# Experts' first loads moved into the small attention's block, empty blocks removed, and alternating row halves in layer 3's maxima

**Profile.** How to read it: one execution, slowest core, us unless ns; L and a number is a source line. 1 busy time by engine, 2 the same in 40 slices (tenths; PEclk the granted TensorE clock), 3 DMA queues, 4 the chain that set the end, 5 groups by cost and what they waited for, 6 DMA issues and landing times. The chain is left out here.

```text
span 3171.6 us, 76646 instructions
## 1 busy us (share of the span) xinstructions
PE 2683.0 (85%) x32393; PEld 2114.9 (67%) x32394; DVE 2200.4 (69%) x3880; ACT 1917.2 (60%) x2968; POOL 1218.9 (38%) x1347
## 2 busy tenths in 40 slices
PE   6999999965899999983676734999999999999995
PEld 5777777744677777762335733788888888888874
DVE  6888788744777778762426755677777777777772
ACT  3777777741577777772105702677777777777762
POOL 2777777730577777770114302111111111111110
PEclk7999999985899999996788755999999999999997
DMA  2000000010000000005586411000000000000002
GB/s 114 25 13 25 25 25 13 13 50 23 24 14 25 25 25 19 19 2 214 204 353 191 134 73 35 2 13 14 14 13 14 13 14 13 13 14 13 2 2 87
DMA packets 33101, 152.72 MB, mean 48 GB/s; under 512 B 3328, under 2 KB 3584, under 8 KB 27392
## 3 DMA queue, kind: packets, MB, share of 16 engines
q1 hardware_dynamic: 30720, 141.63, 12.2%
q0 software_dynamic: 2048, 6.29, 0.5%
HBM read 147.78 MB, written 0.13 MB: 47 GB/s over the span
## 5 line engine op out<-in xcount | busy, mean ns | idle before, releaser
L1136 DVE TENSOR_TENSOR l3x_plo<-l3x_p,l3x_phi 128x512 f16<-128x512 f32 x392 | 290.2, 740 | 120.5 <-ACT l3x_phi L997 115.4
L889 POOL TENSOR_TENSOR l3x_negated<-l3x_shift,l3x_maxima 128x4 f32<-128x4 f32 x56 | 32.9, 587 | 698.9 <-DVE l3x_maxima L1122 698.9
L996 ACT ACTIVATE l3x_p<-psum,l3x_unscale 128x512 f32<-128x512 f32 x392 | 269.3, 687 | 41.3 <-PE psum L1291 38.2
L410 ACT ACTIVATE l0x_p<-psum 128x1024 f32<-128x1024 f32 x196 | 201.3, 1027 | 132.1 <-PE psum L668 99.1
L410 ACT ACTIVATE l1x_p<-psum 128x1024 f32<-128x1024 f32 x196 | 201.3, 1027 | 131.3 <-PE psum L668 98.4
L314 POOL TENSOR_TENSOR l0x_plo<-l0x_p,l0x_phi 128x1024 f16<-128x1024 f32 x98 | 222.1, 2267 | 147.3 <-ACT l0x_phi L411 147.2
L314 POOL TENSOR_TENSOR l1x_plo<-l1x_p,l1x_phi 128x1024 f16<-128x1024 f32 x98 | 221.9, 2264 | 147.1 <-ACT l1x_phi L411 147.0
L997 ACT ACTIVATE l3x_phi<-psum,l3x_unscale 128x512 f16<-128x512 f32 x392 | 267.3, 682 | 0.0
L506 DVE TENSOR_REDUCE l0x_maxima<-psum 128x1 f32<-128x448 f32 x448 | 248.5, 617 | 13.8 <-DVE l0x_vrest L495 7.3
L506 DVE TENSOR_REDUCE l1x_maxima<-psum 128x1 f32<-128x448 f32 x448 | 248.3, 617 | 12.6 <-DVE l1x_vrest L495 0.9
L1118 DVE TENSOR_REDUCE l3x_maxima<-psum 128x1 f32<-128x448 f32 x448 | 256.5, 614 | 0.0
(11 more groups left out here) (828 smaller groups left out, 9696.9 us busy)
## 6 DMA issues: line engine op xcount, KB each, us to landing
experts_up<-w_up SPq DMA_DIRECT2D x32, 1024.0 KB, 18.3
experts_down<-w_down SPq DMA_DIRECT2D x32, 512.0 KB, 22.3
l0x_ctx<-ctxT SPq DMA_DIRECT2D x14, 896.0 KB, 4.6
l1x_ctx<-ctxT SPq DMA_DIRECT2D x14, 896.0 KB, 4.6
l2x_ctx<-ctxT SPq DMA_DIRECT2D x28, 448.0 KB, 4.1
l2x_ctx<-ctx SPq DMA_DIRECT2D x28, 448.0 KB, 3.9
l3x_ctx<-ctxT SPq DMA_DIRECT2D x14, 896.0 KB, 4.5
l3f_w<-mlps SPq DMA_DIRECT2D x3, 2180.0 KB, 8.5
```

The source lines that it names most:

```text
L410: nc.scalar.activation(p32[:, u], src, ACT.Exp)
L996: nc.scalar.activation(shape(p32[:, at % 2]), src, ACT.Exp, scale=unscale[:, g:g + 1])
L1136: nc.vector.tensor_tensor(plo[:, at % 2], p32[:, at % 2], phi[:, at % 2], ALU.subtract).then_inc(plo_ready, 1)
```

**Old kernel.**

| | before |
|---|---|
| median of 3 runs | 3167.58 us |
| the profiled execution's own time | 3173.51 us |
| its span | 3171.6 us |
| TensorE matmul busy | 2683.0 us (85%) |
| VectorE busy | 2200.4 us (69%) |
| ScalarE busy | 1917.2 us (60%) |
| GpSimd busy | 1218.9 us (38%) |
| granted TensorE clock, mean | 0.913 |

**Reference program.**

```python
x = x + _L0_xattn_ref(_layernorm(x, axis=-1), ctx_1024, ...)   # 16 heads of 16
x = x + _L0_attn_ref(_layernorm(x, axis=-1), ...)
x = x + _L0_ffn_ref(_layernorm(x, axis=-1), ...)
x = x + _L1_xattn_ref(...); x = x + _L1_attn_ref(...)
x = x + _L1_ffn_ref(...)      # a router over 32 experts, two per row, and 16 small adaptive experts
x = x + _L2_xattn_ref(...); x = x + _L2_attn_ref(...); x = x + _L2_ffn_ref(...)
x = x + _L3_xattn_ref(...); x = x + _L3_attn_ref(...); x = x + _L3_ffn_ref(...)

def _L3_xattn_ref(x, context, Wq, Wk, Wv, Wo):                 # 16 heads of 64
    q = (x @ Wq).reshape(B, L, H, DH).transpose(0, 2, 1, 3)
    k = (context @ Wk).reshape(B, R, H, DH).transpose(0, 2, 1, 3)
    v = (context @ Wv).reshape(B, R, H, DH).transpose(0, 2, 1, 3)
    attn = jax.nn.softmax(jnp.einsum('bhld,bhrd->bhlr', q, k) * SCALE, axis=-1)
    return jnp.einsum('bhlr,bhrd->bhld', attn, v).transpose(0, 2, 1, 3).reshape(B, L, INNER) @ Wo
```

**Modification.** The loads of the first experts, and of layer 1's and 3's weights, are issued by the sync engine inside the block of the preceding small attention; layer 2's weights are issued inside the block of layer 1's experts, ahead of their further loads. The blocks that held them and those that held only waits are gone, and the engines wait for the weights at their first use. The 8 maxima of layer 3's step take the order head 0, head 1, head 0, head 1, then 2, 3, 2, 3, so that two neighbours use different row halves.

```diff
@@ Core
+        self.behind_small_attention, self.behind_router = None, None
+        self.cross_in = self.weights_in = None
+        self.loaded = 0
@@ narrow_attention, wide_attention and layer 2's cross-attention, first use of the weights (scalar and tensor)
+            act.wait_ge(core.cross_in, core.loaded)
...
+            pe.wait_ge(core.cross_in, core.loaded)
@@ wide_attention
+    def top_head(n):
+
+        return n // 4 * 2 + n % 2, n // 2 % 2
@@ wide_attention, vector
-                nc.vector.tensor_reduce(maxima[:, st // groups % 2, st % groups, n // 2, n % 2:n % 2 + 1],
+                h, blk = top_head(n)
+                nc.vector.tensor_reduce(maxima[:, st // groups % 2, st % groups, h, blk:blk + 1],
@@ wide_attention, tensor
-                g, h, blk = st % groups, n // 2, n % 2
+                g, (h, blk) = st % groups, top_head(n)
@@ the small attentions of layers 0, 1 and 2
+        @block.sync
+        def _(sp):
+            core.behind_small_attention(sp)
...
+            pe.wait_ge(core.weights_in, core.loaded)
@@ first_experts
-    with nc.Block() as block:
-        @block.sync
-        def _(sp):
-            for e in range(AHEAD_EXPERTS):
-                sp.dma_start(up[:, e], core.dram["w_up"][e]).then_inc(up_in[e], 16)
-                sp.dma_start(down[:, e], core.dram["w_down"][e]).then_inc(down_in[e], 16)
     return held
+
+def load_first_experts(core, sp):
+
+    up, down, up_in, down_in = core.experts
+    for e in range(AHEAD_EXPERTS):
+        sp.dma_start(up[:, e], core.dram["w_up"][e]).then_inc(up_in[e], 16)
+        sp.dma_start(down[:, e], core.dram["w_down"][e]).then_inc(down_in[e], 16)
@@ l1_ffn, sync
+            core.behind_router(sp)
             ups(2)
@@ program
+        def place(layer):
+            held = ExitStack()
+            return held, held.enter_context(nc.sbuf_tensor(f"weights{layer}", ...))
+        def load(sp, layer, w):
+            at = cross_columns(layer)
+            sp.dma_start(w[:, 0:at], dram[f"w{layer}"][:, 0:at]).then_inc(cross_in, 16)
+            if layer:
+                load_rest(sp, layer, w)
...
+        held, core.w = place(0)
         with nc.Block() as block:
             @block.sync
             def _(sp):
                 sp.dma_start(core.x[:], dram["x"]).then_inc(x_in, 16)
                 sp.dma_start(core.const[:], dram["const"]).then_inc(const_in, 16)
-        held, core.w = load(0)
+                load(sp, 0, core.w)
+                sp.wait_ge(x_in, 16)
+                sp.wait_ge(const_in, 16)
         for layer in range(4):
             core.layer = f"w{layer}"
-            with nc.Block() as block:
-                @block.sync
-                def _(sp):
-                    if layer == 0:
-                        sp.wait_ge(x_in, 16)
-                        sp.wait_ge(const_in, 16)
-                    sp.wait_ge(cross_in, 16 * (layer + 1))
+            core.loaded = 16 * (layer + 1)
             for n, sub in enumerate(LAYERS[layer]):
                 sub(core)
                 if n == 0:
-                    with nc.Block() as block:
-                        @block.sync
-                        def _(sp):
-                            sp.wait_ge(weights_in, 16 * (layer + 1))
                     if layer < 3:
-                        next_held, next_w = load(layer + 1)
+                        next_held, next_w = place(layer + 1)
                     if layer == 1:
                         experts_held = first_experts(core)
+                        core.behind_small_attention = lambda sp: load_first_experts(core, sp)
+                        core.behind_router = lambda sp: load(sp, 2, next_w)
+                    elif layer < 3:
+                        core.behind_small_attention = lambda sp: load(sp, layer + 1, next_w)
```

More of the change, by code:

```diff
@@ L1463, in _ @@
             outer.vector(dve, chain)
+            dve.wait_ge(core.weights_in, core.loaded)
             inner.vector(dve, chain)
@@ L2868, in program @@
         stored = nc.alloc_semaphore("stored")
-        def load(layer):
+        core.cross_in, core.weights_in = cross_in, weights_in
+        def place(layer):
             held = ExitStack()
-            w = held.enter_context(nc.sbuf_tensor(f"weights{layer}", [P, cols[f"w{layer}"]["_"]], F32,
-                                                  side="right" if layer % 2 else "left"))
-            with nc.Block() as block:
-                @block.sync
-                def _(sp):
[L2878 to L2882, removed]
+            return held, held.enter_context(nc.sbuf_tensor(f"weights{layer}", [P, cols[f"w{layer}"]["_"]], F32,
+                                                           side="right" if layer % 2 else "left"))
+        def load(sp, layer, w):
[3 more added lines that the diff above has]
+                load_rest(sp, layer, w)
         def cross_columns(layer):
@@ L2896, in _ @@
                 sp.dma_start(core.const[:], dram["const"]).then_inc(const_in, 16)
-        held, core.w = load(0)
+                load(sp, 0, core.w)
+                sp.wait_ge(x_in, 16)
+                sp.wait_ge(const_in, 16)
+        core.behind_first_chunks = lambda sp, w: load_rest(sp, 0, w)
         for layer in range(4):
             core.layer = f"w{layer}"
-            with nc.Block() as block:
-                @block.sync
-                def _(sp):
-                    if layer == 0:
-                        sp.wait_ge(x_in, 16)
-                        sp.wait_ge(const_in, 16)
-                    sp.wait_ge(cross_in, 16 * (layer + 1))
-            core.behind_first_chunks = (lambda sp, w: load_rest(sp, 0, w)) if layer == 0 else None
+            core.loaded = 16 * (layer + 1)
             for n, sub in enumerate(LAYERS[layer]):
@@ L2911, in program @@
                 if n == 0:
-                    with nc.Block() as block:
-                        @block.sync
-                        def _(sp):
-                            sp.wait_ge(weights_in, 16 * (layer + 1))
+                    core.behind_first_chunks = None
                     if layer < 3:
-                        next_held, next_w = load(layer + 1)
+                        next_held, next_w = place(layer + 1)
                     if layer == 1:
                         experts_held = first_experts(core)
+                        core.behind_small_attention = lambda sp: load_first_experts(core, sp)
+                        core.behind_router = lambda sp: load(sp, 2, next_w)
+                    elif layer < 3:
+                        core.behind_small_attention = lambda sp: load(sp, layer + 1, next_w)
             if layer == 1:
```

**Estimate beforehand.** The prediction took TensorE as layer 3's limit (busy 832.23 of 850 us) and summed 25 us for the gap, 10 for small blocks and start, 18 for maxima: 53 us, so 3114 us, from 3090 to 3134.

**After the run.** The kernel now needs 1.1% less time.

| | before | after |
|---|---|---|
| median of 4 runs | 3167.61 us | 3130.72 us |
| range | 3166.86 to 3171.14 | 3130.14 to 3139.95 |
| the profiled execution's own time | 3173.51 us | 3130.40 us |
| its span | 3171.6 us | 3128.6 us |

The change makes the kernel faster by 36.9 us: ratio 0.9888, 95% interval 0.9868 to 0.9908. The two profiled spans differ by 43.0 us, mostly because the profiled execution of before was itself 5.9 us above its median. So a difference of the two traces has to be read stage by stage, and not as a whole.

A forecast was written before the change was run, and what follows sets the result against it.

The forecast's parts named there:

- layer 3's maxima: Layer 3's cross-attention: pairs on alternating row halves overlap; 18 us taken, less than half of a ceiling near 43 us.
- the small blocks: Eight more small blocks on the path, plus an earlier end of the wait for first weights at program start: together about 10 us.
- the gap ahead of layer 1's small attention: Border where VectorE idled 26.03 us until the expert loads' block ended; issuing beside computation takes about 25 us off the path.
- Layer 2's weights behind the router's start: Layer 2's weights load behind the router's start, where DMA engines have little else to move; counted as nothing.
- one costs about 0.95 us: Price of one small block, from a border with two idling VectorE 2.77 us against 0.84 us with none.
- The bank: Layer 3, a step's first two slots: the second maximum needs a ring bank that VectorE frees only about then.
- the chain from the last maximum over GpSimd to the shift rows already makes TensorE wait 15.8 us in all: Layer 3's shift: a faster TensorE meets this wait sooner, one reason to take only 18 us for the maxima.

**Why the prediction was right on the total, and where its terms missed.**

The total: a gain of 53 us to 3114 us was forecast, with 3090 to 3134 as its range, and a gain of 36.9 us to 3130.7 us was measured, 3.3 us inside the range's slower end. The direction and the largest term were right. The sum was 16 us too large for three reasons: layer 3's maxima (7 us), the small blocks (about 3 us), and about 6 us by which stages that the forecast left alone are longer. All three lie on the same side.

**The main cause: the gap ahead of layer 1's small attention, predicted at 25 us.** This was right, and it is two thirds of the gain. Before, the sixteen expert loads stood in a block of their own, and no engine could pass until the sync engine had issued them all; VectorE idled 26.03 us. After, it idled 1.16 us, 24.9 us less. With the loads put back in a block of their own alone, the kernel took 3145.5 us instead of 3130.7, and VectorE began 0.44 us after the last issue had ended. That accounts for 15 us of the idle time. The other 10 us were layer 2's weights ahead of the experts in the queue, which made the issue slower, and the two small blocks with them: the sixteen loads took 22.4 us to issue before, and 14.3 us with nothing ahead of them. In the changed kernel the first twelve loads took 0.33 to 0.61 us each, and of the last four one took 2.42 and one 4.18 us. With the weights ahead, the slow issues began four loads earlier, with the ninth, here from the kernel before:

```profile
1454.84 4.84 SPq L2097 DMA_DIRECT2D experts_up<-w_up  x1
```

The page "DMA: Bandwidth & Descriptors" of the Trainium skill (Issuing engines are not separate DMA queues) says that the time to initiate a DMA is "usually small relative to the DMA itself". Here that is so for the first twelve. It is not so for the issues of 2.42 and 4.18 us, whose loads of 0.5 MB landed 1.26 and 1.24 us after the load ahead of them.

**Layer 2's weights behind the router's start, counted as nothing.** Right. With them loaded first again, but inside the small attention, the kernel took 3129.8 us, 0.9 us from the changed one, within the scatter of both. All sixteen loads had landed by 1481.82 us in the changed kernel, and TensorE first used them at 1516.90 us. What counted was whether anybody waits for the issue, and not the order of the loads.

**The small blocks and the start, predicted at 10 us.** Too much: the traces show about 7 us. The program starts its first sub-layer 2.4 us earlier, the borders into layer 0's and layer 2's small attention lost 1.60 and 1.84 us, but the border into layer 3's small attention lost only 0.37 us (1.60 to 1.23), and so did the one into layer 2 (1.27 to 0.90); the ones into layers 1 and 3 lost 0.38 and 0.39 us. The step that failed is "one costs about 0.95 us": that price came from a border with two blocks, one that waits and one that issues loads, and it is the mean of two unlike ones. A block that only waits for what has long arrived costs 0.37 us, which leaves 1.2 to 1.5 us for one that issues loads, by an estimate from 1.60 and 1.84 us.

**Layer 3's maxima, predicted at 18 us, below a ceiling of 43.** That pairs on different row halves overlap was right, and the size was not. With the maxima head by head again alone, the kernel took 3142.3 us, so they are worth 11.6 us by the medians and 11 to 12 us by the steps (78.42 against 79.20 us for four). Three things hold them down, and the prediction named only the first of them, so the term that was mis-sized is what TensorE's waits give back.

- The bank, which was named: in the first two of the four slots a pair takes 0.55 us as before, in the last two 0.35 us. The second maximum there takes the bank of the key product of the same slot, which VectorE frees late. So TensorE's time on maxima fell by only 21.5 us (123.5 to 101.9), half of 43. In a kernel with the alternating order, VectorE's reductions cut to half their columns, and the value product put in front of the key product, these pairs overlapped too, and TensorE's time on maxima was 79.5 us. But that kernel was 7.3 us slower than the same one with the key product in front, and in it the next value product waited for the same bank. So for the pairs of those two slots the key's bank sets the time, and not the maxima's rows.
- VectorE, which was not: it is 0.78 busy over the stage, but from its first instruction of the second slot to the fifth it has no pause over 0.1 us, and it is the one that makes the lower half of the probabilities. In the changed kernel, VectorE and the matmuls that wait for it in the fifth slot:

```profile
2519.07 0.69 DVE L1147 TENSOR_TENSOR l3x_plo<-l3x_p,l3x_phi 128x512 f16<-128x512 f32 x1
2519.68 0.42 DVE L1120 TENSOR_TENSOR l3x_v<-psum,l3x_v 128x256 f16<-128x256 f32 x1
2520.01 1.15 DVE L1129 TENSOR_REDUCE l3x_maxima<-psum 128x1 f32<-128x448 f32 x2
2521.19 0.17 DVE L1133 TENSOR_REDUCE l3x_maxima<-l3x_maxima 128x4 f32<-128x12 f32 x1
2521.27 0.68 DVE L1147 TENSOR_TENSOR l3x_plo<-l3x_p,l3x_phi 128x512 f16<-128x512 f32 x1
```

```profile
2522.01 0.20 PE L1316 MATMUL psum<-l3x_v,l3x_phi 128*128 128x65 f16 x1 [0.30 <-DVE l3x_plo L1147]
```

TensorE, 0.4 us ahead of its old place after two faster pairs, waits 0.30 us for a subtraction of VectorE that ends at 2521.95 us. No such wait stands in three of four steps of the kernel before. With VectorE's reductions cut to half their columns (half of the keys left out of the maximum) this wait was gone in those steps, and the alternation was worth 16.5 us instead of 11.6.

- GpSimd, which was not either: in the fourth step of each chunk TensorE waits twice for a part of VectorE's that met a GpSimd instruction, 1.44 us in all before and 1.84 us after, so that step gained 0.11 us where the other three of the same chunk gained 0.22 us on average. That the waits end with those parts is shown by 24 of 24 of them; no kernel without the meeting was tried.

**A reading that failed: "the chain from the last maximum over GpSimd to the shift rows already makes TensorE wait 15.8 us in all".** The number is right and the reading is wrong. It is one wait of 15.7 us ahead of the stage's first shift. From then on no product of the shift waits longer than 0.04 us in the changed kernel, and a faster TensorE did not meet that wait. A sum in a group's row says nothing of how it is spread; the view of the waits has the count and the longest beside it.

**What stays open.** The traces differ by 43.0 us and the medians by 36.9. Of the traces' difference, 5.7 us lie in layer 2's cross-attention, beyond the 1.84 us of its border. Its rows (stretch, length, then busy time and count of TensorE's matmuls, its weight loads, VectorE, ScalarE and GpSimd, granted clock, DMA share, GB/s) in the kernel before, in the changed one, and in the changed one with VectorE's reductions cut to half:

```profile
1668.41:1830.47 162.06, 115.60 (x589) 102.30 (x589) 115.11 (x119) 103.06 (x102) 59.55 (x28) 0.80 0.50 161
```

```profile
1643.34:1797.85 154.51, 107.15 (x589) 94.20 (x589) 114.41 (x119) 102.95 (x102) 60.68 (x28) 0.86 0.52 167
```

```profile
1644.58:1806.95 162.37, 114.87 (x589) 102.69 (x589) 114.78 (x119) 103.17 (x102) 61.73 (x28) 0.81 0.50 158
```

The stage took 162 us where the granted clock was 0.80 or 0.81, and 153 to 155 us at 0.86 to 0.88 in the six other traces. As a kernel with the change shows the long form too, and both such profiled executions lie above their kernels' medians, by 5.9 and 4.9 us, this is most likely scatter, and the medians leave it out.

Against it, layer 0's small attention, layer 1's cross-attention without the gap, and the last sub-layer are 1.9, 1.9 and 2.0 us longer after than before. The six other traces of kernels with the change show the same sign: 1.1 to 2.7 us, 0.2 to 2.9 us and 0.3 to 2.3 us over the one trace of before. In the last sub-layer the length goes with the granted clock, 40.1 and 40.4 us at 0.84 and 41.4 to 42.3 us at 0.82 or 0.83. These 5.8 us are about what the gap, the blocks and the maxima add up to beyond the medians' gain (24.9 + 7 + 11 = 43 against 36.9 us). Whether the change causes them was not tried.

**What to carry to other kernels.**

A block that only issues loads holds every engine for as long as the issue takes, and here the issue slowed after eight to twelve large loads: put such loads beside computation, and read the idle time of the compute engines at the border as their price. Before the gain of a faster product is multiplied by its count, follow what it shares with its neighbours: which buffer it takes and who frees it, and whether the engine that feeds the next consumer has any pause in just that stretch. An engine that is 0.78 busy over a stage can be the limit in half of it.

**What the runs showed of the hardware.**

Two products of 64 rows each that use different halves of the rows run at the same time at full length: 0.35 us for the pair against 0.35 us for one, at a granted clock of 1.00 (2.4 GHz), where two on the same half take 0.54 to 0.56 us. The second one needs its PSUM bank free at that moment: where the bank came late, the pair took 0.55 us on different halves as well. By the Trainium skill, "TensorEngine Tiling (Array Packing)", Key Properties, different tiles "can execute LdWeights and Matmul in parallel"; this trace agrees.

VectorE's subtraction of two operands in SBUF took 1.53 us instead of 0.69 us where it met a GpSimd subtraction of 2.09 us. It was recorded from 2578.22 us and ended at 2579.75 us, 0.55 us after GpSimd's had ended at 2579.20 us, and all 24 that met such an instruction in the trace ended 0.55 us after it. The Trainium skill, "SBUF — State Buffer", section "SBUF: two separate sides", calls the port pair that the two engines share "an exclusive lock, not a bandwidth split"; this trace agrees, since VectorE's end follows GpSimd's end and not a share of the rate. TensorE waits for these parts in the fourth step of each chunk, which the alternating order made only 0.11 us shorter, or 0.17 us with VectorE's reductions halved.
